# Routing of two top-1 expert layers moved into the layers that feed them

## The chip, the cores and the metric

The kernel runs on one core of a Trainium2 chip. The metric is the device time of one execution in microseconds. TensorE (PE) does the matrix products, VectorE (DVE) and ScalarE (ACT) the elementwise work and all reads of the accumulators, GpSimd (POOL) elementwise work and the indirect DMAs, SyncE (SP) the other DMAs. Each engine runs its own instruction list in order, and waits on semaphores that the others raise.

## What is computed

Six layers work on 2048 rows of 128 numbers (8 sequences of 256 rows): a feed-forward layer F0 (a shared expert and 8 experts of which two are weighted), causal attention A0, F0 again, a top-1 expert layer F1, windowed attention A1, F1 again. The part that matters here is F1, which the reference writes as a sum over masked experts; x is normalised over its 128 numbers first, and half of the result is added to x:

```python
logits = jnp.einsum('bsd,de->bse', x, router_w) + router_b
probs = jax.nn.softmax(logits, axis=-1)
top1 = jnp.argmax(probs, axis=-1)
out = jnp.zeros_like(x)
for i in range(E):
    h = jnp.einsum('bsd,df->bsf', x, w1[i]) + b1[i]
    a, g = jnp.split(h, 2, axis=-1)
    y = jnp.einsum('bsh,hd->bsd', a * jax.nn.sigmoid(g), w2[i]) + b2[i]
    out = out + jnp.where((top1 == i)[..., None], y, 0.0)
```

## The kernel before

The residual x stands in SBUF as 16 tiles of 128 rows; four tiles make a chunk. `phases` is F0, A0, F0, F1, A1, F1, and each engine's program goes through it in that order, so the work of one layer follows the work of the layer before on every engine.

F0 walks over the four chunks j and, in each, nine experts q (`k = 9 j + q`). PE does `up(k+1)`, then odd jobs that are hung on certain q, then `down(k)`; ACT applies Silu between, DVE multiplies (L983, the hidden product) and adds the four result tiles to the residual (L947). DVE's odd jobs are the gates of the next chunk and the statistics of its normalisation, POOL's are the normalised rows (L489), the low halves of split numbers, and, between, the splitting of F1's weights into a high and a low part (L456, L462).

A1 is pipelined over the eight sequences; the last step of it has only one sequence to finish. PE fills its waits there with dummy products (`fill`).

F1 sends each row only through its own expert. It begins when the layer before has ended, with a prologue in series: statistics and normalisation of 16 tiles (`layer_norm`, L840 to L852, with POOL's power at L449), transposition (L1253), router products (L1259), the choice of an expert (`first_of_max`, L1158 to L1163), ranks of the rows by products with ones and a triangle (L1593 to L1600), from that a slot number for every row (L1166 to L1177), sixteen indirect DMAs by POOL (L556) that write the rows into a buffer `xs_dram` in HBM, ordered by expert, and a table with the expert of each block of 128 slots. Then a loop (`slot_tiles`) takes 23 such blocks: SP loads one (L414), PE turns it (L1616), multiplies it by its expert's weights (L1627 to L1629), turns the hidden rows and multiplies again (L1646), DVE adds the bias (L1223), and POOL scatters the result by row number (L583; in the last layer L578, which adds into the output). The blocks are contiguous in `xs_dram`; a block's row numbers come back by a DMA (L775) once all rows are written. Most turns of `slot_tiles` are a hardware loop on every engine. Each POOL put is preceded by a copy of its addresses and two tiny instructions (L562, L572).

Of the kernel before, what the change touches and what calls it, by code (L numbers as in the profile page):

```python
# [10 lines left out]
F32 = mybir.dt.float32  # L11
# [3 lines left out]
U32 = mybir.dt.uint32  # L15
# [61 lines left out]
def macaron(nc, d, out, phases=("F0", "A0", "F0", "F1", "A1", "F1")):  # L77
    ctx = ExitStack()
    with ctx:
# [16 lines left out]
        k128 = sb("k128", [P, E, NT])  # L96
        cols = sb("cols", [P, 4])
        small = sb("small", [2 * E, 3 * 16 + NS + 1])
# [81 lines left out]
        onehot = sb("onehot", [P, NT, E], BF16)  # L180
        ohsum = sb("ohsum", [P, 2, E], BF16)
        gtk = sb("gtk", [P, E, NT])
        ntl = sb("ntl", [P, 3, E])
        spare = sb("spare", [P, 1])
        spare_pool = sb("spare_pool", [P, 2])
        zero8 = sb("zero8", [P, E])
        slotf = sb("slotf", [P, NT])
        slot = sb("slot", [P, NT], U32)
        gtT = sb("gtT", [2 * E, 16])
        ntT = sb("ntT", [2 * E, 1])  # L190
        offT = sb("offT", [2 * E, 2])
        cmpT = sb("cmpT", [2 * E, 2, NS])
        ohT = sb("ohT", [2 * E, NS])
        eid = sb("eid", [1, NS], I32)

        xg = q16[:, 0].rearrange("p g k -> p (g k)")[:, 0:512].bitcast(F32).rearrange("p (a k) -> p a k", a=2)
        ids = sb("ids", [P, NT])
        idf = sb("idf", [P, NS])
        idu = sb("idu", [P, NS], U32)
        unused = sb("unused", [P, NS])  # L200
        rest = sb("rest", [P, NS])
        idt = sb("idt", [P, 2], U32)
        xgh = sb("xgh", [P, 2, P], F32R)
        xgl = sb("xgl", [P, 2, P], F32R)
        ysb = att
        PS = ctx.enter_context(nc.psum_tensor("PS", [P, 8, 512], F32))
# [4 lines left out]
        xs_dram = [nc.dram_tensor(f"xs_dram{k}", [NS * P, P + 1], F32).ap() for k in range(phases.count("F1"))]  # L211
        yt_dram = nc.dram_tensor("yt_dram", [1 + (NT + NS) * P, P], F32).ap()
        ZW = 512
        ZEROED = [(k, lo, min(lo + ZW, NS * (P + 1))) for k in range(len(xs_dram)) for lo in range(0, NS * (P + 1), ZW)]


        k128T = small[:, 0:16]
        tri_incl = small[:, 16:32]
        tri_excl = small[:, 32:48]
        iota_s = small[:, 48:48 + NS]  # L220
        eid_col = small[:, 48 + NS:49 + NS]
# [7 lines left out]
        AT_CWT, AT_BIAS, AT_TURN, AT_LOGITS = 2, 3, 4, 6  # L229
# [5 lines left out]
        def tile_of(x, i):  # L235
# [6 lines left out]
            "const": [(masks, "c_masks"), (tri, "c_tri"), (k128, "c_k128"),  # L242
# [19 lines left out]
        s_zero = sem("zero_ready")  # L262
# [5 lines left out]
            "F1": "ln dln rstd xn tr xt lgt dch oh cnt ntT incl sl ohT eidp eid scat idld unused idf xld0 xld1 trx xh xl up sg h trh hT dn y idt put0 put1 back0 back acc",  # L268
# [33 lines left out]
        def chunk_ready(eng, n, c):  # L302
# [1454 lines left out]
```

## Time and profile before

| | us |
|---|---|
| median of 3 runs | 946.29 |
| the three runs | 945.5, 946.29, 956.17 |
| the profiled execution's own time | 952.25 |
| its span, first to last instruction | 950.5 |
| PE / DVE / ACT / POOL busy in the span | 769.4 / 507.8 / 396.6 / 414.6 |
| mean granted TensorE clock | 0.862 |

The span is what the trace shows; the 1.75 us between it and the execution's own time lie outside of the instructions. Busy times are of one engine each and overlap. A releaser behind an idle time ("<-") is the instruction that ended the wait. A granted clock of 1.00 is TensorE's 2.4 GHz, 0.50 is 1.2 GHz.

### The profile page before, as it was taken

What the parts mean: (1) busy time and instruction counts of PE and PEld (TensorE: products, weight loads), DVE (VectorE), ACT (ScalarE), POOL (GpSimd) and SP (SyncE); (2) the same over time, 40 slices, a digit from 0 to 9 for tenths busy, and PEclk for the clock granted to TensorE, in tenths of its full rate; (3) what the DMA queues carried; (4) which work ended last, traced back from release to release, by engine and by line L of the source; (5) the groups of instructions that cost most, each with busy time, mean ns of one, the idle gap of its engine ahead of it and who ended that gap; (6) DMA issues with size and microseconds to landing.
All of it is one profiled execution on the core that took longest, in us unless ns stands there. A gap on an engine that the chain in (4) does not pass through costs nothing.

```text
span 950.5 us, 22292 instructions
## 1 busy us (share of the span) xinstructions
PE 769.4 (81%) x8058; PEld 594.2 (63%) x8059; DVE 507.8 (53%) x1410; ACT 396.6 (42%) x739; POOL 414.6 (44%) x488
## 2 busy tenths in 40 slices
PE   5998969999999979996407885699989997418884
PEld 4787746666676567785406774477767775406763
DVE  4778766677766157778512332656645552403331
ACT  4544316677666534441103332245545552103331
POOL 2445225477666524401561444134534453243555
PEclk9999977799999569998558999679979995559998
DMA  9411100000000010001111111000000001021220
GB/s 313 162 46 70 65 1 2 2 2 2 0 1 2 2 67 23 1 1 67 59 55 28 37 39 54 14 1 3 2 3 3 2 3 46 12 45 27 29 35 8
DMA packets 27494, 31.72 MB, mean 33 GB/s; under 512 B 10905, under 2 KB 21282, under 8 KB 27154
## 3 DMA queue, kind: packets, MB, share of 16 engines
q1 hardware_dynamic: 15824, 24.06, 7.7%
q0 software_dynamic: 5072, 4.68, 2.4%
q10 hardware_dynamic: 6514, 1.81, 0.9%
q8 instruction: 59, 0.97, 0.4%
q14 instruction: 25, 0.20, 0.1%
HBM read 21.77 MB, written 9.21 MB: 33 GB/s over the span
## 4 chain that ended last, share of the span: by engine, by line
PE 63%; DVE 13%; issue 9%; ACT 6%; POOL 4%; DMA 2%; DVEq 1%; POOLq 0%; ACTq 0%
PE PS L1394 6%; PE PS L1308 5%; PE PS L1240 5%; PE PS L1401 4%; PE PS L1241 4%; PE PS L1242 4%; PE PS L1627 4%; PE PS L1485 3%; PE PS L1481 3%; POOL xs_dram L556 3%; PE PS L1423 3%; PE PS L1629 2%; ACT big L790 2%; PE PS L1628 2%; PE PS L1429 2%
## 5 line engine op out<-in xcount | busy, mean ns | idle before, releaser
L537 POOL TENSOR_TENSOR big<-stage,big 128x512 f16<-128x512 f32 x160 | 183.9, 1166 | 140.5 <-ACT stage L718 140.2
L714 ACT ACTIVATE big<-PS 128x512 f16<-128x512 f32 x160 | 96.1, 601 | 46.4 <-PE PS L1458 30.2
L449 POOL TENSOR_TENSOR rstd<-ve,halfpow 128x4 f32<-128x4 f32 (+1 forms) x32 | 28.9, 904 | 179.9 <-DVE ve L1045 65.6
L1075 DVE TENSOR_REDUCE mpad<-PS 128x4 f16<-128x512 f32 x96 | 66.7, 697 | 73.0 <-PE PS L1429 60.5
L718 ACT ACTIVATE stage<-PS 128x512 f32<-128x512 f32 x160 | 96.5, 603 | 2.9 <-POOL big L537 2.9
L1394 PE MATMUL PS<-masksb,identb 128*128 128x512 bf16 x256 | 94.8, 418 | 3.4 <-DVE mpad L1075 0.9
L1308 PE MATMUL PS<-w,big 128*128 128x128 f32 x576 | 80.8, 284 | 10.2 <-DVE big L983 10.2
L1308 PEld LDWEIGHTS PS<-w,big 128*128 128x128 f32 x576 | 73.4, 195 | 21.8 <-DVE big L983 18.1
L700 ACT ACTIVATE stage<-PS 128x512 f16<-128x512 f32 x64 | 38.8, 606 | 112.8 <-PE PS L1242 58.9
L947 DVE SCALAR_TENSOR_TENSOR residual<-PS,cw,residual 128x128 f32<-128x128 f32 x288 | 80.5, 342 | 5.9 <-PE PS L1308 5.9
L983 DVE SCALAR_TENSOR_TENSOR big<-PS,b,big 128x512 f32<-128x512 f32 x72 | 54.0, 750 | 43.9 <-ACT big L664 43.3
L1213 DVE TENSOR_TENSOR big<-PS,big 128x512 f32<-128x512 f32 x46 | 31.8, 692 | 82.9 <-ACT big L790 82.9
L664 ACT ACTIVATE big<-PS,b 128x512 f32<-128x512 f32 x72 | 49.2, 683 | 61.4 <-PE PS L1242 61.3
L790 ACT ACTIVATE big<-PS 128x512 f32<-128x512 f32 x46 | 27.5, 597 | 107.3 <-PE PS L1629 107.3
L1240 PE MATMUL PS<-v1h,w1h 128*128 128x512 f32 x144 | 65.2, 452 | 2.9 <-DVE v1l L970 2.9
L1627 PE MATMUL PS<-v1h,xgh 128*128 x92 | 42.5, 462 | 25.9 <-DVE xgl L1206 25.9
L1075 DVE TENSOR_REDUCE mtmp<-PS 128x4 f32<-128x512 f32 x64 | 43.7, 691 | 32.6 <-PE PS L1423 32.5
L562 POOL TENSOR_TENSOR spare_pool<-halfpow 128x1 f32<-128x1 f32 x88 | 28.9, 328 | 70.9 <-DVE att L1223 69.7
L1242 PE MATMUL PS<-v1l,w1h 128*128 128x512 f32 x144 | 58.8, 408 | 0.0
L1241 PE MATMUL PS<-v1h,w1l 128*128 128x512 f32 x144 | 58.8, 408 | 0.0
L1401 PE MATMUL PS<-masksb,identb 128*128 128x224 bf16 x304 | 55.0, 280 | 0.0
L1240 PE MATMUL PS<-xTh,wqkh 128*128 128x256 f32 x128 | 47.2, 369 | 8.2 <-issue 4.3
(225 smaller groups left out, 1776.2 us busy)
## 6 DMA issues: line engine op xcount, KB each, us to landing
stage<-in_w SPq DMA_DIRECT2D x8, 512.0 KB, 4.2
last_row<-in_w_last SPq DMA_DIRECT2D x8, 512.0 KB, 4.0
q<-xs_dram SPq DMA_DIRECT2D x46, 64.0 KB, 1.9
xs_dram<-mpad SPq DMA_DIRECT2D x10, 256.0 KB, 3.4
v<-in_w SPq DMA_DIRECT2D x1, 2048.0 KB, 8.8
big<-in_wqk SPq DMA_DIRECT2D x2, 512.0 KB, 5.3
out_x<-residual SPq DMA_DIRECT2D x1, 1024.0 KB, 3.9
stage<-in_w ACTq DMA_DIRECT2D x1, 896.0 KB, 8.6
```

The lines of the kernel that those rows point to most:

```text
L537: pool.tensor_tensor(prob16[1][:, at_r, :, :], prob[:, r % 2, :, :], prob16[0][:, at_r, :, :], ALU.subtract).then_inc(s["pl"], 1)
L714: act.activation(prob16[0][:, (NR * par + r) % 8, :, :], sc, ACT.Exp)
L718: act.activation(prob[:, r % 2, :, :], sc, ACT.Exp).then_inc(s["pf"], 1)
L947: dve.scalar_tensor_tensor(out=X[:, tile, :], in0=PS[:, 6 + k % 2, t * P:(t + 1) * P], scalar=cw[:, tile, EXPERT[q]:EXPERT[q] + 1], in1=X[ ...
L1075: dve.tensor_reduce(dst, PS[:, r % 2, :].rearrange("p (g k) -> p g k", g=G), AX.X, ALU.max, negate=True).then_inc(s["mx"], 1)
L1240: pe.matmul(out_, wh, xh, start=True, stop=False)
L1241: pe.matmul(out_, wl, xh, start=False, stop=False)
L1242: return pe.matmul(out_, wh, xl, start=False, stop=stop)
L1308: ins = pe.matmul(PS[:, 6 + k % 2, t * P:(t + 1) * P], hid[:, k % 2, t * P:(t + 1) * P], w2[:, EXPERT[q], :], start=True, stop=True)
L1394: pe.matmul(PS[:, bank, :].rearrange("p (g k) -> p g k", g=G), identb[:], masksb[:, which, :].unsqueeze(1).broadcast_to([P, G, P]), start= ...
L1401: pe.matmul(PS[:, 7, 2 * H * (HD + 1):], identb[:], masksb[:].rearrange("p a c -> p (a c)")[:, 0:512 - 2 * H * (HD + 1)], start=True, stop ...
L1627: pe.matmul(o, xgh[:, par, :], vh[:, bass.ds(at, HID)], start=True, stop=False)
```

## The change

F1's chunks are now prepared one by one inside the layer before, as soon as that layer has finished a chunk. `ROUTED` names the places in the second F0: statistics, transposition, router products, choice, rank and slot numbers of chunks 0 to 2 are hung on places (j, q) of it, and POOL normalises the rows and scatters chunks 0 and 1 there. In A1 the same is done in the last step, for chunks 0 to 2, on `r`, the round of that step. Chunk 3, and what is left of the others, follows at F1's own start.

So that a chunk can be scattered before the counts of all experts are known, `xs_dram` gets a region of 2048 rows per expert, and a row's place is its region plus the count of earlier rows of its expert. The blocks are found by a computed first row (`first_row`), which SP reads into a register for each load (`value_load`). The row number comes along as a 129th column of the loaded block, and DVE makes the put address from it. One buffer serves both F1 layers; it is cleared by eight DMAs of 1 MB from a constant of zeros, in place of twelve of 256 KB and less.

Beside this: `slot_tiles` is written out in full on every engine, without a hardware loop; the copy and the two tiny POOL instructions before each put are gone; the statistics of F0's later chunks move to F0's start, the transposition of the next chunk to q = 3 and the biases to q = 4, a gate step (`without_two`) from q = 8 to q = 0; all eight weight splittings are done in the two F0 layers (the last two were in F1's prologue); the splitting of A1's weights (`attention_weights`) moves from F1's prologue into its slot loop.

```diff
+        ROUTED = {"stats": [(1, 2), (2, 2), (3, 0)], "aggregates": [(1, 3), (2, 3), (3, 1)],
+                  "turn": [(1, 6), (2, 6), (3, 4)], "logits": [(1, 7), (2, 7), (3, 5)],
+                  "choose": [(1, 8), (2, 8), (3, 6)], "rank": [(2, 0), (3, 0), (3, 7)],
+                  "slots": [(2, 1), (3, 1), (3, 8)]}
...
-        def slot_tiles(eng, tasks):
...
+        def slot_tiles(tasks, other={}):
...
+            for t in range(-3, NS + 1):
                 for task, ahead in tasks:
-                    p = (t + ahead) % 2
-                    turn = (t + ahead - p) // 2
-                    if steady:
-                        task((r + turn) * 2 + p, p, r + turn, False)
-                    elif 0 <= t + ahead < NS:
-                        task(t + ahead, p, turn, turn == 0)
...
-            with eng.Fori(lo // 2, hi // 2) as r:
-                step(0, r, True)
-                step(1, r, True)
...
+                    if 0 <= t + ahead < NS:
+                        task(t + ahead, (t + ahead) % 2, (t + ahead) // 2, t + ahead < 2)
+                if t in other:
+                    other[t]()
...
+                        at = sp.value_load(first_row[0:1, i:i + 1], min_val=0, max_val=(E * NT - 1) * P)
                         if not first:
                             sp.wait_ge(s["trx"], NS * m + i - 1)
-                        sp.dma_start(xg[:, par, :], xs_dram[m][bass.ds(i * P, P), 0:P]).then_inc(s[f"xld{par}"], 16)
+                            sp.wait_ge(s["idu"], NS * m + i - 1)
+                        sp.dma_start(xg[:, par, :], xs_dram[bass.ds(at, P), :]).then_inc(s[f"xld{par}"], 16)
...
+            def scatter(n, c):
+                s, m, rows = ph[n], nth[n], rows_of[nth[n]][c]
+                pool.wait_ge(s["idc"], 4 * m + c + 1)
+                if c == 0:
+                    pool.wait_ge(ld["zero"], 16 * ZEROED)
+                pool.wait_ge(s["xn"], 5 * (4 * m + c + 1))
+                pool.wait_ge(s["sl"], 4 * m + c + 1)
+                for t in range(c * CH, (c + 1) * CH):
+                    pool.indirect_dma_start(
+                        out=xs_dram, out_offset=bass.IndirectOffsetOnAxis(ap=slot[:, t:t + 1], axis=0),
+                        in_=rows[:, t - c * CH, :], in_offset=None).then_inc(s["scat"], 16)
...
+                                if is_last(now) and n in feeds:
+                                    if 3 <= r < 6:
+                                        rstd_of(ph[feeds[n]], 4 * nth[feeds[n]] + r - 3, slice((r - 3) * CH, (r - 2) * CH))
+                                    if r == NR - 1:
+                                        scatter(feeds[n], 0)
...
-                        if not first:
-                            pool.wait_ge(s[f"put{par}"], (NTP[par] * m + k) * 16)
-                        elif par == 0:
-                            pool.wait_ge(s["idf"], m + 1)
-                        if not first:
-                            small(0)
-                        pool.tensor_copy(idt[:, par:par + 1], idu[:, bass.ds(i, 1)]).then_inc(s["idt"], 1)
-                        pool.wait_ge(s["idt"], (NS + 1) * m + i + 2)
+                        pool.wait_ge(s["idu"], NS * m + i + 1)
                         pool.wait_ge(s["y"], NS * m + i + 1)
-                        small(1)
...
+            def choose(n, c):
...
+                c_.link(dve.tensor_reduce(top, lg, AX.X, ALU.max))
+                c_.link(dve.tensor_tensor(eq, lg, top.unsqueeze(2).broadcast_to([P, CH, E]), ALU.is_equal))
+                c_.link(dve.tensor_tensor(eq, eq, em8[:, 0:CH, :], ALU.mult))
+                c_.link(dve.tensor_reduce(first, eq, AX.X, ALU.min))
+                c_.link(dve.tensor_tensor(onehot[:, at + 1:at + 1 + CH, :], em8[:, 0:CH, :],
+                                          first.unsqueeze(2).broadcast_to([P, CH, E]), ALU.is_equal))
+                c_.link(dve.tensor_reduce(r8[3][:, CH, :], onehot[:, at:at + 1 + CH, :].rearrange("p t e -> p e t"),
+                                          AX.X, ALU.add))
+                dve.tensor_copy(onehot[:, at + 1 + CH, :], r8[3][:, CH, :]).then_inc(s["oh"], 1)
...
+            def rank(n, c):
...
+                pe.matmul(o, onesb[:], ekb[:].unsqueeze(1).broadcast_to([P, CH, E]), start=True, stop=False,
+                          skip_group_check=True)
+                pe.matmul(o, onesb[:], onehot[:, at:at + 1, :].broadcast_to([P, CH, E]), start=False, stop=False,
+                          skip_group_check=True)
+                for back in range(1, CH):
+                    pe.matmul(o[:, back:CH, :], onesb[:], onehot[:, at + 1:at + 1 + CH - back, :],
+                              start=False, stop=False, skip_group_check=True)
+                pe.matmul(o, trib[:], onehot[:, at + 1:at + 1 + CH, :], start=False, stop=True,
+                          skip_group_check=True).then_inc(s["rk"], 1)
...
+                    row_stats(n, 3)
+                    row_aggregates(n, 3)
+                    if m:
+                        row_numbers(n, 3)
+                        row_slots(n, 2)
+                    normalised_rows(n, 3)
+                    choose(n, 3)
+                    row_slots(n, 3)
```

POOL's list at the end of the second F0 and the start of the first F1. Before (the last chunk's rows of F0, then F1's prologue; the DMA is the scatter):

```order
L489 TENSOR_SCALAR xn<-residual,mv,rstd 128x128 x4
L492 TENSOR_TENSOR v1l<-xT,v1h 128x512
L449 TENSOR_TENSOR rstd<-ve,halfpow 128x4 x4
L546 TENSOR_TENSOR router_w<-router_w,router_last 128x8
L547 TENSOR_SCALAR b_all<-b_all 128x1024
L456 TENSOR_TENSOR stage<-stage,last_row 128x1024
L462 TENSOR_TENSOR v1l<-stage,v1h 128x1024
L556 DMA xs_dram<-xn,slot 2944x129 x16
```

Now (the first of its rows is the low half of F0's last chunk; the last two stand in F1):

```order
L559 TENSOR_TENSOR wqkl<-xT,wqkh 128x512
L500 TENSOR_TENSOR stage<-stage,last_row 128x1024
L532 DMA xs_dram<-xn,slot 16384x129 x4
L506 TENSOR_TENSOR v1l<-stage,v1h 128x1024
L493 TENSOR_TENSOR rstd<-ve,halfpow 128x4
L518 MEMSET xn 128x4
L520 TENSOR_SCALAR xn<-residual,mv,rstd 128x127 x4
L532 DMA xs_dram<-xn,slot 16384x129 x4
L605 TENSOR_SCALAR b_all<-b_all 128x1024
L493 TENSOR_TENSOR rstd<-ve,halfpow 128x4
L532 DMA xs_dram<-xn,slot 16384x129 x8
```

Eight of the sixteen scatter DMAs moved ahead of F0's end, and the power for the last chunk (the second L493) is the first thing that POOL does in F1.

POOL's list at the end of A1 and the start of the last F1. Before (L537 is the low part of the attention's probabilities):

```order
L527 TENSOR_TENSOR residual<-residual,bp 128x256
L537 TENSOR_TENSOR big<-stage,big 128x512 x16
L449 TENSOR_TENSOR rstd<-ve,halfpow 128x4 x4
L556 DMA xs_dram<-xn,slot 2944x129 x16
```

Now (L647 is that low part):

```order
L637 TENSOR_TENSOR residual<-residual,bp 128x256
L647 TENSOR_TENSOR big<-stage,big 128x512 x12
L493 TENSOR_TENSOR rstd<-ve,halfpow 128x4
L647 TENSOR_TENSOR big<-stage,big 128x512
L493 TENSOR_TENSOR rstd<-ve,halfpow 128x4
L647 TENSOR_TENSOR big<-stage,big 128x512
L493 TENSOR_TENSOR rstd<-ve,halfpow 128x4
L647 TENSOR_TENSOR big<-stage,big 128x512 x2
L532 DMA xs_dram<-w,slot 16384x129 x8
L493 TENSOR_TENSOR rstd<-ve,halfpow 128x4
L532 DMA xs_dram<-stage,slot 16384x129 x4
L532 DMA xs_dram<-xn,slot 16384x129 x4
```

Three of the four powers moved between the low parts, and the power of the last chunk now stands behind eight scatter DMAs.

DVE's list at the end of A1. Before (L1092 and L1094 divide the last sequence's result, L1125 adds its projection, the rest is the start of F1):

```order
L1092 RECIPROCAL rec<-PS 128x32
L1094 TENSOR_TENSOR att<-PS,rec 128x256
L1125 TENSOR_TENSOR residual<-PS,residual 128x256
L1151 COPY xn<-ids 128x16
L1152 MEMSET xn 128x16
L840 BN_STATS stats<-residual 128x6 x4
L843 BN_AGGR mv<-stats 128x2 x4
```

Now (L966 to L974 are the choice for chunk 2, L983 to L986 slot numbers of chunks 0 and 1):

```order
L985 TENSOR_REDUCE slotf<-r 128x4
L986 CAST slot<-slotf 128x4
L966 TENSOR_REDUCE r<-PS 128x4
L967 TENSOR_TENSOR r<-PS,r 128x32
L968 TENSOR_TENSOR r<-r,em 128x32
L969 TENSOR_REDUCE r<-r 128x4
L970 TENSOR_TENSOR onehot<-em,r 128x32
L972 TENSOR_REDUCE r<-onehot 128x8
L974 CAST onehot<-r 128x8
L1234 RECIPROCAL rec<-PS 128x32
L1236 TENSOR_TENSOR att<-PS,rec 128x256
L983 TENSOR_TENSOR r<-PS,onehot 128x32
```

The slot numbers of chunk 0 and the choice for chunk 2 now stand ahead of the division that ends A1.

## Rows read from the trace of the kernel before

**Rows 1.** Windows: stretch, length, busy PE, PEld, DVE, ACT, POOL, clock, DMA share, GB/s.
```profile
445.30:499.50 54.20, 12.13 (x73) 11.41 (x73) 23.03 (x82) 5.45 (x7) 32.69 (x26) 0.51 0.26 80
803.20:849.20 46.00, 12.21 (x73) 11.33 (x73) 15.49 (x80) 2.39 (x4) 19.52 (x20) 0.50 0.15 49
```

**Rows 2.** Timeline, first prologue: start, length, engine, line, operation, idle before, releaser.
```profile
444.13 1.13 DVE L947 SCALAR_TENSOR_TENSOR residual<-PS,cw,residual 128x128 f32<-128x128 f32 x4 [0.22 <-PE PS L1308]
...
446.94 1.03 POOL L449 TENSOR_TENSOR rstd<-ve,halfpow 128x4 f32<-128x4 f32 x1 [34.45 <-DVE ve L845]
...
448.16 1.11 DVE L852 TENSOR_SCALAR xn<-residual,mv,rstd 128x127 f32<-128x127 f32 x4
...
474.90 0.17 DVE L1177 CAST slot<-slotf 128x16 uint32<-128x16 f32 x1
...
499.49 0.45 PE L1616 MATMUL PS<-ident,q 128*128 128x128 f32 x1 [22.36 <-DMA q<-xs_dram]
```

**Rows 3.** Timeline, end of A1 and second prologue.
```profile
802.80 0.42 DVE L1125 TENSOR_TENSOR residual<-PS,residual 128x256 f32<-128x256 f32 x1 [2.47 <-PE PS L1567]
...
807.39 1.09 PE L1253 MATMUL PS<-ident,xn 128*128 128x128 f32 x4 [4.62 <-DVE xn L852]
...
808.51 0.60 ACT L768 ACTIVATE xT<-PS 128x512 f32<-128x512 f32 x1 [7.02 <-PE PS L1253]
...
810.62 1.72 PE L1259 MATMUL PS<-router_w,xT 128*128 128x8 f32 x8
...
825.73 1.05 POOL L556 DMA_INDIRECT xs_dram<-xn,slot  x1 [13.57 <-DVE slot L1177]
...
844.75 0.96 POOL L556 DMA_INDIRECT xs_dram<-xn,slot  x1 [0.31 <-issue]
...
849.16 0.44 PE L1616 MATMUL PS<-ident,q 128*128 128x128 f32 x1 [21.82 <-DMA q<-xs_dram]
```

**Rows 4.** Timeline of PE, second F0: the gate's router products of a chunk.
```profile
414.94 0.95 PE L1283 MATMUL PS<-gate_w,xT 128*128 128x8 f32 x8
```

**Rows 5.** Timeline of DVE, second F0: two linked small operations.
```profile
426.07 0.17 DVE L926 TENSOR_REDUCE r<-r 128x4 f32<-128x32 f32 x1
426.27 0.18 DVE L927 RECIPROCAL r<-r 128x4 f32<-128x4 f32 x1
```

**Rows 6.** Waits, second F0: who waited for whom, us in total, times, longest.
```profile
PEld PS L1308 <- DVE big L983: 8.2, 10, 1.1
```

**Rows 7.** Timeline: one DVE operation beside POOL's work, and the same without.
```profile
465.46 2.43 POOL L456 TENSOR_TENSOR stage<-stage,last_row 128x1024 f32<-128x1024 f32 x1
...
465.73 2.31 DVE L867 TENSOR_TENSOR r<-r,em 128x128 f32<-128x128 f32 x1
...
819.96 0.29 DVE L867 TENSOR_TENSOR r<-r,em 128x128 f32<-128x128 f32 x1
```

**Rows 8.** Timeline of PE, slot loops: the first product of a block.
```profile
519.65 0.50 PE L1627 MATMUL PS<-v1h,xgh 128*128 x1 [0.34 <-DVE xgl L1206]
...
575.63 0.50 PE L1627 MATMUL PS<-v1h,xgh 128*128 x1 [0.36 <-DVE xgl L1206]
...
855.65 0.79 PE L1627 MATMUL PS<-v1h,xgh 128*128 x1 [2.02 <-DVE xgl L1206]
...
860.71 0.49 PE L1627 MATMUL PS<-v1h,xgh 128*128 x1 [1.06 <-DVE xgl L1206]
...
871.09 0.49 PE L1627 MATMUL PS<-v1h,xgh 128*128 x1 [0.43 <-DVE xgl L1206]
...
929.05 0.50 PE L1627 MATMUL PS<-v1h,xgh 128*128 x1 [0.36 <-DVE xgl L1206]
...
932.47 0.49 PE L1627 MATMUL PS<-v1h,xgh 128*128 x1 [0.33 <-DVE xgl L1206]
```

**Rows 9.** Timeline, end of the last layer: the last result and its put.
```profile
940.36 0.29 DVE L1223 SCALAR_TENSOR_TENSOR att<-PS,b_all 128x128 f32<-128x128 f32 x1 [2.38 <-DMA out_x<-att,idt]
...
942.21 1.56 POOL L578 DMA_INDIRECT out_x<-att,idt  x1 [0.53 <-issue]
```

More of the change, by code:

```diff
@@ new lines, in row_stats, with row_aggregates @@
+            def row_stats(n, c):
+                s, m = ph[n], nth[n]
+                chunk_done(dve, n, c)
+                ln = Chain(dve, s["dln"], 2 * CH * (4 * m + c))
+                for t in range(c * CH, (c + 1) * CH):
+                    ln.step(dve.bn_stats(stats[:, t, :], X[:, t, :]))
+            def row_aggregates(n, c):
+                s, m = ph[n], nth[n]
+                ln = Chain(dve, s["dln"], 2 * CH * (4 * m + c) + CH)
+                ln.wait()
+                for t in range(c * CH, (c + 1) * CH):
+                    ln.step(dve.bn_aggr(mv[:, t, :], stats[:, t, :]))
+                ln.wait()
+                dve.tensor_scalar(ve[:, c * CH:(c + 1) * CH], mv[:, c * CH:(c + 1) * CH, 1], EPS, None, ALU.add)\
+                   .then_inc(s["ln"], 1)
@@ L1227, in _ @@
                     dve.wait_ge(s_router, 2)
-                    slot_tiles(dve, [(hidden, 1), (low, 2), (result, -1)])
+                    other = {}
+                    if n in ready_in and n + 1 < len(phases):
+                        other = {4: lambda: attention_weights_scaled(ready_in[n]),
+                                 8: lambda: attention_weights_low(ready_in[n])}
+                    slot_tiles([(hidden, 1), (low, 2), (result, -1)], other)
                     if n != LAST:
@@ new lines, in route @@
+            def route(n, c):
+                s, m = ph[n], nth[n]
+                if c == 0:
+                    pe.wait_ge(ld["f1"], 16 * len(LOADS["f1"]))
+                    pe.wait_ge(s_router, 1)
+                else:
+                    pe.wait_ge(s["oh"], 4 * m + c)
+                pe.wait_ge(s["xt"], 4 * m + c + 1)
+                for t in range(CH):
+                    at = LOGIT_COLS.start + t * E
+                    ins = pe.matmul(PS[:, LOGIT_BANK[m], at:at + E], turned_of[m][c % 2][:, t * P:(t + 1) * P], router_w[:],
+                                    start=True, stop=True)
+                ins.then_inc(s["lgt"], 1)
@@ L1594, in _ @@
[L1594 to L1601 removed]
+                    if m:
+                        rank(n, 2)
@@ L1608, in _ @@
+                    pe.matmul(tab[:, 64:64 + NS], ends[:], ohT[:], start=True, stop=True).then_inc(s["eidp"], 1)
+                    pe.wait_ge(s["eid"], 2 * (m + 1))
                     pe.wait_ge(s_stage_l, E)
```

537 lines of the change are left out of this document (313 added, 224 removed).

## The prediction

> **What bounds the kernel now.** I read the windows first, one for each stage, then the timeline of the stages that stood out, then the waits of the stage that takes over the work. The windows name two stretches in which no engine is busy for long [rows 1]: 54.20 us after the second F0, in which PE works 12.13 us, and 46.00 us after A1, with 12.21 us of PE. The reader is to see that the sum of all engines there is small and that each is idle for most of it: this is a chain, one engine at a time. These are the prologues of the two F1 layers.
>
> The timeline shows the chain. The second F0 ends with its last addition at 444.13 + 1.13 = 445.26; the first block of rows reaches PE at 499.49, so 54.2 us [rows 2]. After A1 it is 802.80 + 0.42 = 803.22 to 849.16, so 45.9 us [rows 3]. In the second, about 22 us are normalising, routing and ranking (to 825.73), 20.0 us the sixteen scatters (825.73 to 844.75 + 0.96), and 3.45 us the way from the last scatter's end over landing and load to PE. One scatter follows another every (844.75 - 825.73)/15 = 1.27 us. The first prologue is longer since POOL still splits weights there, and DVE waits for it [rows 7].
>
> **The part that stays at the front of F1.** One chunk of four is left. Its chain, from the end of the layer before: statistics until POOL's power begins 1.68 us, power 1.03, 0.19 to the rows, rows 1.11 [rows 2]; transposition 1.09, copy 0.60, router products 1.72 [rows 3]; the choice, seven linked operations at 0.20 us each (426.27 - 426.07) [rows 5], 1.4; the rank's six small products, taken as 0.5, between 0.3 and the 1.72 of the router's eight; three linked operations for the slots, 0.6. That is 9.9 us, and eight handovers between engines at 0.1 each make it 10.7. Then four scatters, 3 x 1.27 + 0.96 = 4.8, and 3.45 to PE. New there is SP's register read of the first row. No row shows one on SP; I bound it by 0 and by the 1.03 us of POOL's power, the longest of the small operations here, and take 0.5, near the small DVE operations with a handover on both sides. The sum is 19.5 us. The table of blocks runs beside the scatters and needs less than their 4.8 us by the same 0.20 us a step. The Trainium skill, "DMA: Bandwidth & Descriptors", section "Latency and other measured facts", gives such a `tensor_load` a floor of about 600 ns; by it the sum would be 19.6; no row here shows it.
>
> **First F1: 54.2 - 19.5 = 34.7 us less.** POOL is free when the chunk's power is due: its last work in F0 is a scatter and one scaling. The scatter of chunk 2 (5.1 us) fits between that power and the slots of chunk 3, 7 us later.
>
> **A1's end and the second F1.** A1's last step takes on three chunks. PE pays three times transposition and router products at the slower level, 3 x (1.09 + 1.72), and two ranks, 9.4 us in a step in which it already fills its time with dummies; DVE's choice for chunk 2 (1.4) stands ahead of the division that ends A1, part of it beside a rank. I take 10 us later for A1's end, between 5 (at the faster level the router products take 0.95 [rows 4], not 1.72 [rows 3]) and 13. Then POOL is the queue to watch: chunk 0's slots come about 5 us before A1's new end, so its four scatters fill these 5 us, chunk 1's four take 5.1 us more, and the power of chunk 3 stands behind them. It begins 5.1 instead of 1.68 us after the end, so this prologue takes 19.5 + 3.4 = 22.9. The gain is 45.9 - 22.9 - 10 = 13.0 us, between 5 and 20.
>
> **The second F0 pays.** Each of three chunks adds on PE a transposition (half of 1.09 at the full clock, 0.55), router products of the gate's size, 0.95 [rows 4], and a rank at 0.25: 5.2 us in all. DVE gets three times statistics, choice and slots (1.5 + 1.4 + 0.6), 10.5 us. PE there is mostly ahead: it waits for DVE's hidden product ten times, 8.2 us in the layer [rows 6]. The statistics that leave q = 0 for F0's start take some of these waits along; the choice at q = 8 brings similar ones. I take 2 us off for the former (0 to 6) and 1.5 on for the latter (0 to 10.5, if nothing of DVE's work is hidden), so +4.7. The first F0 has only the former: -2.
>
> **Slot loops.** In the hardware loop a block takes (575.63 - 519.65)/16 = 3.50 us in the first and (929.05 - 871.09)/16 = 3.62 us in the last layer; written out, 932.47 - 929.05 = 3.42 [rows 8]. Sixteen blocks each: 1.3 + 3.2 = 4.5 us less (0 if the loop instructions aren't what costs). From the last result to its put pass 942.21 - 940.65 = 1.56 us, of which 0.53 are issue [rows 9]; the copy and tiny instructions are the rest. As a put waits for the result, and the result for the put two before, I take 1 us for the first layer's end and 1.5 for the last: -2.5 (0 to -4).
>
> **At nothing.** The clearing of the buffer is larger, but runs during A0, where little else uses the DMA queues; without that cover it would delay chunk 0's first scatter only. The splitting of A1's weights in the slot loop hides behind a block's PE products; uncovered it is 1 or 2 us of DVE. The two weight splittings more in F0 are on POOL, whose work there has a chunk's time of slack; late, they would hold ACT, and with it PE.
>
> **Sum.** -34.7 - 13.0 + 4.7 - 2 - 4.5 - 2.5 = -52.0. Against the profiled execution's own 952.25 this gives 900.3; that execution lies 6.0 above the median of the runs, 946.29, and the same difference from the median gives 894. I predict 894.
>
> **Rivals.**
> - *The POOL queue eats the second layer's gain.* For it: four engines hand on small pieces in A1's last step, and every wait of PE delays the sequence that ends A1. Against: in A1 POOL has little else. The 13 us go: 907. Chance 0.12.
> - *The chunks come too late in F0*, so that the change doesn't do what it says: POOL's list there is long, and each of its waits holds all behind it. If the scatters of two more chunks remain at F0's end, 8 x 1.27 = 10 us: 904; with PE waiting for POOL's rows at a chunk's border, 910. Against: the places in `ROUTED` leave several q between. Chance 0.10.
> - *DVE and POOL block one another.* A DVE operation of 0.29 us took 2.31 and ended with POOL's 2.43 us one that had begun before it [rows 7]: 2.0 us lost. The change puts POOL's long operations beside DVE's choices. If four of the operations in a chunk's choice and slots met one, 3 x 4 x 2.0 = 24 us in F0: 918. The Trainium skill, "SBUF — State Buffer", section "SBUF: two separate sides", says that the two engines share a port pair as an exclusive lock, taken by a DVE operation with two SBUF inputs or in a two-port mode. By that rule the trace agrees, 2.31 against 0.29. Against the full price: most of the new operations read an accumulator or reduce, and POOL waits often. Chance 0.10.
> - *Slower: TensorE stays at the lower clock in the slot loops.* Both prologues run at 0.50 [rows 1], and the loop begins so: two first products lay 860.71 - 855.65 = 5.06 us apart, not 3.42 [rows 8]. If what brought the clock back in both loops failed now, 42 of 46 blocks would pay 1.64 us, 69 us: 963. It decides from 32 slow blocks on (52/1.64). Against: the loops' products are the same, denser if anything. Chance 0.02.
> - *More than forecast*: the last step of A1 hides its additions and the borders in F0 gain. 8 to 18 us: 876 to 886. Chance 0.14.
>
> **How the numbers follow.** The forecast, 886 to 902, has the remaining 0.52. The range 877 to 915 takes in the forecast, the first two rivals, nearly all of the last and part of the third, and leaves out about 0.18. A difference of 2%, 19 us, is about what a measurement of this kernel can tell from none. Faster by more means below 927: all cases but the lower clock and what I haven't thought of, 0.95. Within 2% 0.03, slower 0.02.
>
> **What would show it.** The two stretches between the layer before and the first block: about 20 and 23 us. The second F0 about 5 us longer, with PE's waits for the hidden product near 8 us. A1's end some 10 us later, with DVE's choices ahead of the division. Blocks at 3.42 us. Wrong would be: DVE operations of 2 us beside POOL in F0, PE waiting for POOL's rows at a chunk's border, or a power of chunk 3 that waits in POOL's queue longer than 5 us.

## The result and the profile after

The changed kernel takes 894.37 us (median of 4 runs, 891.78 to 898.7) against 945.89 before, a ratio of 0.9487 with a 95% interval of 0.9408 to 0.9567. The ratio takes the means of the fast runs, 894.8 and 943.2; the slow run of 956.17 before, and one of 1221.18 (granted clock 0.537) among six later runs of the changed kernel, are left out of it and of the comparisons below. The forecast was 894. The profiled execution took 892.43, its span is 890.6, its mean granted clock 0.898.

The stages are cut at the last addition to the residual of a layer (for the first F1 at the addition of its first chunk, with which A1 begins; the other three end 3.9 us later before and after) and at the first turned block of an F1. Beside the first trace of each kernel stands the second one, from the experiments.

| us | before | before, 2nd | after | after, 2nd | forecast of the change |
|---|---|---|---|---|---|
| first F0 | 119.8 | 121.4 | 118.8 | 118.7 | -2 |
| A0 | 212.6 | 205.7 | 205.8 | 206.4 | 0 |
| second F0 | 112.9 | 112.9 | 118.3 | 119.9 | +4.7 |
| first F1, prologue | 54.2 | 54.3 | 20.3 | 20.4 | -34.7 |
| first F1, blocks | 95.0 | 97.4 | 94.1 | 94.2 | -2.3 |
| A1 | 208.8 | 206.0 | 213.6 | 216.6 | +10 |
| second F1, prologue | 45.9 | 46.3 | 24.1 | 24.1 | -23.0 |
| second F1, blocks | 101.3 | 101.1 | 95.6 | 95.8 | -4.7 |
| span | 950.5 | 945.2 | 890.6 | 896.1 | -52.0 |

Windows of the changed kernel for the two prologues; the columns are those of [rows 1]:

```profile
442.80:463.20 20.40, 4.51 (x30) 3.66 (x30) 6.89 (x40) 0.60 (x1) 8.87 (x9) 0.57 0.23 81
770.90:794.90 24.00, 4.49 (x29) 3.61 (x29) 7.44 (x44) 0.60 (x1) 13.30 (x14) 0.50 0.24 85
```

They answer to [rows 1]: 54.20 and 46.00 us there. PE's work in them fell from 12 to 4.5 us, POOL's from 32.69 and 19.52 to 8.87 and 13.30. Both are still chains.

Timeline of the first prologue after, which answers to [rows 2]:

```profile
441.72 1.12 DVE L1075 SCALAR_TENSOR_TENSOR residual<-PS,cw,residual 128x128 f32<-128x128 f32 x4
...
444.52 1.04 POOL L493 TENSOR_TENSOR rstd<-ve,halfpow 128x4 f32<-128x4 f32 x1 [8.75 <-DVE ve L943]
...
453.17 0.17 DVE L986 CAST slot<-slotf 128x4 uint32<-128x4 f32 x1
...
454.15 0.96 POOL L532 DMA_INDIRECT xs_dram<-xn,slot  x1 [3.47 <-DVE slot L986]
...
457.94 0.96 POOL L532 DMA_INDIRECT xs_dram<-xn,slot  x1 [0.30 <-issue]
461.28 16.87 SPq L457 DMA_DIRECT2D q<-xs_dram  x6
...
463.18 0.45 PE L1817 MATMUL PS<-ident,q 128*128 128x128 f32 x1 [6.91 <-DMA q<-xs_dram]
```

POOL is idle when the power is due, and the slots of chunk 3 are written at 453.34, 10.5 us after the layer's end (the sum had 10.7). Then come 0.81 us until the first scatter, 4.75 for the four, and 4.28 to PE.

Timeline of A1's end and the second prologue after, which answers to [rows 3]:

```profile
765.68 0.17 DVE L986 CAST slot<-slotf 128x4 uint32<-128x4 f32 x1
...
766.70 1.05 POOL L532 DMA_INDIRECT xs_dram<-w,slot  x1 [9.31 <-DVE slot L986]
...
767.21 0.35 DVE L1234 RECIPROCAL rec<-PS 128x32 f32<-128x32 f32 x1
...
770.49 0.42 DVE L1269 TENSOR_TENSOR residual<-PS,residual 128x256 f32<-128x256 f32 x1 [1.96 <-PE PS L1769]
...
772.34 0.17 DVE L943 TENSOR_SCALAR ve<-mv 128x4 f32<-128x4 f32 x1
...
776.61 1.04 POOL L493 TENSOR_TENSOR rstd<-ve,halfpow 128x4 f32<-128x4 f32 x1
...
786.21 0.96 POOL L532 DMA_INDIRECT xs_dram<-xn,slot  x1 [3.47 <-DVE slot L986]
...
789.99 0.96 POOL L532 DMA_INDIRECT xs_dram<-xn,slot  x1 [0.30 <-issue]
793.06 37.05 SPq L457 DMA_DIRECT2D q<-xs_dram  x12
...
794.97 0.45 PE L1817 MATMUL PS<-ident,q 128*128 128x128 f32 x1 [6.63 <-DMA q<-xs_dram]
```

Here POOL is the queue: the statistics of chunk 3 are there at 772.51, the power starts at 776.61, when eight scatters have been issued. The reader should also see that POOL then waits 3.47 us for the slots of chunk 3.

First products of two blocks, and the last result with its put (which answer to [rows 8, 9]):

```profile
853.52 0.49 PE L1828 MATMUL PS<-v1h,xgh 128*128 x1 [0.33 <-DVE xgl L1352]
...
856.93 0.49 PE L1828 MATMUL PS<-v1h,xgh 128*128 x1 [0.33 <-DVE xgl L1352]
...
881.24 0.29 DVE L1369 SCALAR_TENSOR_TENSOR att<-PS,b_all 128x128 f32<-128x128 f32 x1 [1.55 <-PE PS L1847]
882.39 1.56 POOL L669 DMA_INDIRECT out_x<-att,idu  x1 [0.30 <-issue]
```

A block takes 3.41 us, and the put starts 0.86 us after the result instead of 1.56.

### The profile page after: what moved, and what is told of

The parts are those of the page before. It is cut to its first block, busy times and chain, and to the rows that moved or that the text cites. A ratio compares the mean times of both kernels' runs of the same rounds, so it can differ in the third digit from the quotient of the medians.

```text
span 890.6 us, 21924 instructions
## 1 busy us (share of the span) xinstructions
PE 751.6 (84%) x8080; PEld 582.3 (65%) x8080; DVE 523.7 (59%) x1506; ACT 395.5 (44%) x740; POOL 398.5 (45%) x369
## 4 chain that ended last, share of the span: by engine, by line
PE 64%; DVE 16%; issue 8%; ACT 7%; DMA 2%; POOL 1%; POOLq 0%; DVEq 0%; SPq 0%; ACTq 0%
PE PS L1588 6%; PE PS L1488 5%; PE PS L1390 5%; PE PS L1391 4%; PE PS L1392 4%; PE PS L1595 4%; PE PS L1828 4%; DVE big L1361 3%; PE PS L1679 3%; PE PS L1675 3%; PE PS L1617 3%; ACT big L882 3%; PE PS L1830 3%; PE PS L1829 3%; PE PS L1623 2%
## 5 line engine op out<-in xcount | busy, mean ns | idle before, releaser
L647 POOL TENSOR_TENSOR big<-stage,big 128x512 f16<-128x512 f32 x160 | 183.8, 1165 | 132.1 <-ACT stage L821 132.0
L817 ACT ACTIVATE big<-PS 128x512 f16<-128x512 f32 x160 | 96.2, 601 | 38.2 <-PE PS L1652 23.8
L1588 PE MATMUL PS<-masksb,identb 128*128 128x512 bf16 x256 | 90.5, 400 | 4.6 <-ACT stage L821 1.6
L1488 PEld LDWEIGHTS PS<-w,big 128*128 128x128 f32 x576 | 72.4, 193 | 21.6 <-DVE big L1113 16.4
L803 ACT ACTIVATE stage<-PS 128x512 f16<-128x512 f32 x64 | 38.8, 607 | 106.4 <-PE PS L1392 57.2
L493 POOL TENSOR_TENSOR rstd<-ve,halfpow 128x4 f32<-128x4 f32 (+1 forms) x32 | 28.1, 878 | 109.0 <-DVE ve L1187 63.5
L669 POOL DMA_INDIRECT out_x<-att,idu x23 | 35.9, 1561 | 57.1 <-DVE att L1369 56.1
L1217 DVE TENSOR_REDUCE mtmp<-PS 128x4 f32<-128x512 f32 x64 | 43.6, 691 | 28.5 <-PE PS L1617 28.4
L1828 PE MATMUL PS<-v1h,xgh 128*128 x92 | 42.9, 466 | 20.4 <-DVE xgl L1352 20.4
L674 POOL DMA_INDIRECT yt_dram<-att,idu x23 | 22.5, 979 | 70.2 <-DVE att L1369 70.2
L1847 PE MATMUL PS<-v,big 128*128 x368 | 49.0, 276 | 1.9 <-DVE att L1369 1.4
L1847 PEld LDWEIGHTS PS<-v,big 128*128 128x128 f32 x368 | 44.7, 192 | 2.8 <-issue 2.8
## 6 DMA issues: line engine op xcount, KB each, us to landing
xs_dram<-in_c_zero SPq DMA_DIRECT2D x8, 1032.0 KB, 20.7
```

The lines of the kernel that those rows point to most:

```text
L647: pool.tensor_tensor(prob16[1][:, at_r, :, :], prob[:, r % 2, :, :], prob16[0][:, at_r, :, :], ALU.subtract).then_inc(s["pl"], 1)
L817: act.activation(prob16[0][:, (NR * par + r) % 8, :, :], sc, ACT.Exp)
L1217: dve.tensor_reduce(dst, PS[:, r % 2, :].rearrange("p (g k) -> p g k", g=G), AX.X, ALU.max, negate=True).then_inc(s["mx"], 1)
L1488: ins = pe.matmul(PS[:, 6 + k % 2, t * P:(t + 1) * P], hid[:, k % 2, t * P:(t + 1) * P], w2[:, EXPERT[q], :], start=True, stop=True)
L1588: pe.matmul(PS[:, bank, :].rearrange("p (g k) -> p g k", g=G), identb[:], masksb[:, which, :].unsqueeze(1).broadcast_to([P, G, P]), start= ...
L1828: pe.matmul(o, xgh[:, par, :], vh[:, bass.ds(at, HID)], start=True, stop=False)
```

## The experiments

Each starts from the changed kernel if nothing else is said. A time is the median of 4 to 6 runs (`e8_before_again` has one); where a stage is named, its time comes from the trace. The kernel before, run beside each group of experiments, had medians of 943 to 951 us, so a few us between runs of different groups are read from the stages and not from the times.

**One side undone.** `e1_a1_in_front` takes A1 out of `feeds`, and the second F1 prepares all chunks at its front, one after another; `e2_f0_in_front` does the same for the second F0 and the first F1 (with accumulator banks of their own for transposed rows and logits).

```diff
-        feeds = {n - 1: n for n, kind in enumerate(phases) if kind == "F1"}
+        feeds = {n - 1: n for n, kind in enumerate(phases) if kind == "F1" and phases[n - 1] == "F0"}
...
+                        for c in range(4):
+                            rstd_of(s, 4 * m + c, slice(c * CH, (c + 1) * CH))
+                        for c in range(4):
+                            scatter(n, c)
```

> The changed kernel, but A1's last step routes nothing; the second F1 does all four chunks at its front, chunk by chunk. Theory (the gain of the second F1 is scatters and choices that run beside A1's end, at a price in A1's end): A1's end comes 9.8 us earlier than in the changed kernel, and its prologue grows from 24.1 to about 40 us (about 15 to the first slots, sixteen scatters of 1.27 = 20, 3.9 to PE), so 6 us slower than the changed kernel, about 900. Rival (most of the gain is the chunkwise order inside F1, in which scatters overlap the choices of later chunks, and A1's end eats the rest): prologue about 34, time about 894 or below.

Measured: 901.0 us. A1 from the addition of its sixth step to its end takes 28.9 us instead of 38.2, so its end is 9.3 earlier; the prologue takes 38.4 instead of 24.1. Timeline, A1's end and the first turned block:

```profile
763.29 0.42 DVE L1278 TENSOR_TENSOR residual<-PS,residual 128x256 f32<-128x256 f32 x1 [2.48 <-PE PS L1790]
...
802.12 0.44 PE L1846 MATMUL PS<-ident,q 128*128 128x128 f32 x1 [11.03 <-DMA q<-xs_dram]
```

So doing three chunks in A1 is worth 14.3 - 9.3 = 5.0 us. The front that prepares all four chunks one after another takes 38.4, where the kernel before took 45.9: 7.5 us come from the new front of F1 itself, which goes chunk by chunk, with scatters beside later choices. Theory and rival both hold a part.

> The changed kernel, but the second F0 routes nothing; the first F1 does all four chunks at its front. The reordering inside F0 (statistics at the start, other places) stays. Theory (the routed work of PE, 5.2 us, is the whole price in F0): the second F0 is back at 113 us (118.3 in the changed kernel), the first F1's prologue grows from 20.3 to about 40, so 14 us slower than the changed kernel, about 908. Rival (the reordering costs F0, not the routing): the second F0 stays near 118, and the kernel comes at about 914.

Measured: 907.87 us; the prologue is 38.8, the second F0 116.2. Timeline, the second F0's end and the first turned block:

```profile
440.81 1.13 DVE L1097 SCALAR_TENSOR_TENSOR residual<-PS,cw,residual 128x128 f32<-128x128 f32 x4 [0.22 <-PE PS L1522]
...
480.76 0.45 PE L1859 MATMUL PS<-ident,q 128*128 128x128 f32 x1 [11.52 <-DMA q<-xs_dram]
```

Preparing chunks in F0 is worth 38.8 - 20.3 = 18.5 us, paid with 2.1; the other 15.4 of the 33.9 come from the front itself (54.2 to 38.8), which is chunkwise now and has no weight split in it. But F0 did not go back to 112.9, and it is not at 118.3 either: neither theory holds. Waits of PE's weight loads for the hidden product in the second F0, in the changed kernel and in this one (columns as in [rows 6]):

```profile
PEld PS L1488 <- DVE big L1113: 7.8, 10, 2.2
```

```profile
PEld PS L1522 <- DVE big L1135: 12.6, 10, 2.5
```

Before, it was 8.2 [rows 6]. Without the routed work, F0 has more of these waits than the kernel before. With it they are shorter and the layer is only 2.1 us longer, so most of the routed products fall into them. Two DVE comparisons of this run point at what makes them:

```profile
367.74 1.90 DVE L1070 TENSOR_TENSOR r<-r,r 128x32 f32<-128x32 f32 x1
...
394.24 1.90 DVE L1070 TENSOR_TENSOR r<-r,r 128x32 f32<-128x32 f32 x1
```

Each takes 0.19 us elsewhere and stands here beside one of POOL's weight splits. With a third of 0.89 and an addition of 1.61 (else 0.17), the stretched operations hold 5.6 of the 5.8 us by which DVE is busier in this layer than in the kernel before (88.70 and 82.88), where no such operation is stretched. This is taken up below.

**The loop and the copies.** `e3_hardware_loop` brings the hardware loop back on SP, PE, ACT and DVE (the splitting of A1's weights then stands in the written-out turns ahead of it); `e4_copies_before_puts` stays written out but brings POOL's copy and tiny instructions back.

```diff
+            with eng.Fori(lo // 2, hi // 2) as r:
+                turn_of(0, r, True)
+                turn_of(1, r, True)
```

```diff
+                        if not first:
+                            pool.wait_ge(s[f"put{par}"], (NTP[par] * m + k) * 16)
+                            small(0)
+                        pool.tensor_copy(idt[:, par:par + 1], idu[:, i:i + 1]).then_inc(s["idt"], 1)
```

> The changed kernel with the hardware loop back in the slot loops of SP, ACT, DVE and PE; POOL stays written out, without its copies. Theory (the loop is what a block cost more): blocks at 3.50 to 3.62 us instead of 3.42, sixteen per layer, so 1.3 + 3.2 = 4.5 us slower than the changed kernel, about 899. Rival (POOL's copy and tiny instructions ahead of each put were the cost): blocks stay at 3.42, 894.

Measured: 898.02 us. Timeline of PE, first products of blocks in the last layer:

```profile
824.06 0.49 PE L1843 MATMUL PS<-v1h,xgh 128*128 x1 [0.45 <-DVE xgl L1367]
...
827.68 0.49 PE L1843 MATMUL PS<-v1h,xgh 128*128 x1 [0.53 <-DVE xgl L1367]
...
831.21 0.49 PE L1843 MATMUL PS<-v1h,xgh 128*128 x1 [0.45 <-DVE xgl L1367]
```

3.62 and 3.53 in turn, 3.575 on average; the first F1's results lie 3.50 apart. The stages of blocks are 1.3 and 2.5 us longer. So it is the loop that makes a block cost more.

> The changed kernel, written out, with the copy of the addresses and the two tiny POOL instructions back ahead of each put. Theory (the hardware loop was the cost of a block): blocks stay at 3.42 us, only the last put of each layer comes later, by under 1 us each: 895. Rival (the copies were the cost): blocks at 3.5 to 3.6 us, about 899.

Measured: 898.86 us. Blocks are at 3.44, as the theory had it; yet the last layer's blocks take 2.6 us more, not under 1. Timeline of its end:

```profile
885.37 0.18 POOL L667 TENSOR_TENSOR spare_pool<-halfpow 128x1 f32<-128x1 f32 x1 [0.66 <-DMA out_x<-att,idt]
885.42 0.29 DVE L1381 SCALAR_TENSOR_TENSOR att<-PS,b_all 128x128 f32<-128x128 f32 x1 [3.15 <-DMA out_x<-att,idt]
...
889.29 1.56 POOL L681 DMA_INDIRECT out_x<-att,idt  x1 [0.52 <-issue]
```

The last result but one waits 3.15 us for the landing of the put two before, and the last put starts 1.54 us after its result instead of 0.86. So the rival's time came out, but not its mechanism. By stages the loop costs 3.8 us (1.3 and 2.5) and the copies 3.1 (0.5 and 2.6); the forecast had 4.5 and 2.5.

**POOL's queue in the second F1.** `e5_rank_early` moves one rank on PE. `e6_power_between` also issues the power of chunk 3 after two of chunk 1's scatters and moves the choice for chunk 2 behind A1's division. `e7_two_in_front` routes chunk 2 in F1 instead of in A1's last step, and has the power ahead of all of chunk 1's scatters.

```diff
-                                if r == 7:
+                                if r == 6:
                                     rank(into, 0)
```

```diff
-                        scatter(n, 1)
+                        scatter(n, 1, range(0, 2))
                     rstd_of(s, 4 * m + 3, slice(3 * CH, NT))
+                    if m:
+                        scatter(n, 1, range(2, CH))
...
                             row_slots(feeds[n], 1)
+                            choose(feeds[n], 2)
```

```diff
-                                if r in (5, 6, 7):
-                                    route(into, r - 5)
+                                if r in (5, 6):
+                                    route(into, r - 5)
...
+                        turn_normalised(n, 2)
+                        route(n, 2)
                     turn_normalised(n, 3)
```

> The changed kernel with one line moved on PE: in A1's last step the rank of chunk 0 stands behind the router products of chunk 1 (r = 6) and not behind those of chunk 2 (r = 7). Theory (POOL's queue sets the second F1's prologue: chunk 0's and 1's scatters stand ahead of the power of chunk 3): scatters of chunk 0 begin at 763.9 instead of 766.7 in the profiled execution's terms, the power of chunk 3 2.4 us earlier, and the first slots come 2.4 us earlier; about 892. Rival (chunk 3's own chain of choice and rank sets it): prologue as before, 24.1.

Measured: 893.11 us. The prologue is 22.6 and A1's last two steps 37.5: together 2.1 us less than the 62.3 of the changed kernel.

> As the run before, and beside it POOL's power for chunk 3 stands after two of chunk 1's four scatters, and DVE's choice for chunk 2 behind the division that ends A1. Theory (POOL's queue, and DVE's choice ahead of the division): A1's end 1.3 us earlier; power of chunk 3 at once when its statistics are there; last scatter starts 5.3 us earlier than in the changed kernel; about 889. Rival (PE's products at the lower clock set A1's end, not DVE's order): A1's end as in the changed kernel, 890 to 892.

Measured: 893.15 us. Prologue 20.7, last two steps 36.8: together 4.8 less, 1.5 of it in A1. The median shows less of it than the trace.

> As the run before, but chunk 2 is transposed, routed and ranked at the front of the second F1, not in A1's last step (its normalisation stays), and the power of chunk 3 stands ahead of all of chunk 1's scatters. Theory (three chunks' products at the lower clock are what makes A1's end late, 3.3 us for each, while POOL has eight scatters to do anyway): A1's end 3.3 us earlier than in the changed kernel, the second prologue 22, in all 5.7 us less: 889. Rival (a second chunk in front makes the chain longer than the queue): prologue 26 or more, 892 or above.

Measured: 889.63 us. Prologue 22.3, last two steps 34.3: together 5.8 less. Timeline of POOL: first scatter, power, first scatter of chunk 2, last scatter:

```profile
764.40 1.03 POOL L532 DMA_INDIRECT xs_dram<-w,slot  x1 [6.75 <-DVE slot L990]
...
769.25 1.04 POOL L493 TENSOR_TENSOR rstd<-ve,halfpow 128x4 f32<-128x4 f32 x1
...
775.67 0.96 POOL L532 DMA_INDIRECT xs_dram<-stage,slot  x1 [0.30 <-issue]
...
784.50 0.95 POOL L532 DMA_INDIRECT xs_dram<-xn,slot  x1 [0.30 <-issue]
```

POOL is never idle between the first and the last: (784.50 - 764.40 - 1.04) / 15 = 1.27 us per scatter, so it sets the prologue from its first scatter on. The same kernel again, beside the changed kernel and with more runs:

> The changed kernel once more, as the measure for the two kernels beside it: about 894, its second prologue 24.1 and A1 from its sixth step's addition to its end 38.3 us, as in its first trace.

Measured: 892.47 us (median of five runs); prologue 24.1, last two steps 38.2.

> Chunk 2 at the front of the second F1, rank of chunk 0 early, power of chunk 3 ahead of chunk 1's scatters, again beside the changed kernel. Theory (POOL's queue): 5.8 us below the changed kernel, as in its first trace. Rival (the gain in the trace is lost in other stages): within 2 us of it.

Measured: 887.46 us, 5.0 below the changed kernel; prologue 22.2, last two steps 34.3, so 5.8 in the trace once more. The intervals of the two ratios to the kernel before overlap (0.9320 to 0.9416, and 0.9364 to 0.9468), so the 5.8 us rest on the stages, in which both traces of either kernel agree.

`e11_queue_filled` starts the queue earlier:

```diff
+                                if r == 6:
+                                    rank(into, 0)
                                 if r in (5, 6):
                                     route(into, r - 5)
```

> As e10, and the rank of chunk 0 stands ahead of the router products of chunk 1, its slots ahead of the choice for chunk 1, the power of chunk 3 between chunk 1's scatters. Theory (with two chunks in front POOL is busy from its first scatter to its last, so its start sets the end): the first scatter starts 2.9 us earlier against A1's end, the prologue is 20 instead of 22.3, 8 us below the changed kernel in all. Rival (then chunk 3's slots are late instead): prologue 22.

Measured: 888.22 us, 4.3 below the changed kernel. Prologue 21.1, last two steps 34.3, so 6.9 in the trace. POOL:

```profile
759.84 1.03 POOL L532 DMA_INDIRECT xs_dram<-w,slot  x1 [3.76 <-DVE slot L990]
...
773.04 0.96 POOL L532 DMA_INDIRECT xs_dram<-stage,slot  x1 [2.04 <-DVE slot L990]
...
781.88 0.95 POOL L532 DMA_INDIRECT xs_dram<-xn,slot  x1 [0.30 <-issue]
```

The first scatter starts 5.9 us ahead of A1's end and not 2.9, but now POOL waits 2.04 us for the slots of chunk 2: two thirds of the 3.0 are lost again. The two medians do not tell it from `e10_two_in_front`.

**The clock in A0.** The first trace of the kernel before had 212.6 us in A0, all twelve traces with the changed code (this one and the experiments) 205.0 to 207.5. `e8_before_again` is the kernel before without an edit.

> The kernel before, for a second trace. Theory (when the clock comes back in A0 and A1 is chance from execution to execution): A0 somewhere between 204 and 213 us, not 212.6 again. Rival (the change brings the clock back earlier, about 40 us after A0's start instead of 60): A0 at 212 to 213 us again, where five executions of changed kernels had 205.8 to 207.4.

Measured: 947.01 us, A0 in 205.7. Windows from 160 to 180 us, first trace and this one:

```profile
160.00:180.00 20.00, 19.60 (x225) 13.23 (x220) 10.16 (x18) 8.71 (x17) 9.67 (x10) 0.66 0.00 1
```

```profile
160.00:180.00 20.00, 19.31 (x284) 13.47 (x283) 14.37 (x29) 13.83 (x29) 14.02 (x13) 1.00 0.01 3
```

The columns are those of [rows 1]. The granted clock was 0.66 there in the one, a mean of both levels, and 1.00 in the other; over all of A0 it was 0.86, and 0.90 in the second trace and in the changed kernel's first. So A0's 6.8 us between the two first traces are not the change's.

**DVE and POOL in F0.** `e12_no_overlap` is `e11_queue_filled` with a DVE comparison moved in both F0, and chunk 2's statistics moved in the first.

```diff
                         if q == 0:
                             if j:
                                 without_two(j)
-                            chosen(j)
                         if q == 1:
+                            chosen(j)
                             weights(j)
```

> As e11, and in both F0 layers DVE's comparison that marks the chosen experts (`chosen`) moves from q = 0 to q = 1, away from POOL's low half of a weight split, and in the first F0 the statistics of chunk 2 stand behind the first hidden product, away from POOL's 4.0 us subtraction of the first weights. Theory (DVE and POOL hold one another up; in the changed kernel's F0 layers that stretched a comparison of 0.19 us to 1.90 and 0.67, and an addition of 0.17 us to 3.50): the second F0 takes 116.2 us instead of 118.3, the first about 2 less than 118.7, in all 4 below e11: 884. Rival (PE's waits for the hidden product come from the order of DVE's list, whoever is late): both layers as they were, 888.

Measured: 884.25 us, with a ratio of 0.9402 to the kernel before beside it (0.9348 to 0.9455). `e11_queue_filled`, with 888.22 us, had 0.9369 beside its own (0.9325 to 0.9413), so the times do not show a gain, and the spans of the two traces, 883.4 and 882.6, do not either; what can be read are the stages. Timelines of the changed kernel, DVE and POOL: in the first F0, and in the second.

```profile
14.69 4.00 POOL L565 TENSOR_TENSOR w1l<-stage,w1h 128x1792 fp32r<-128x1792 f32 x1 [6.03 <-ACT w1h L756]
```

```profile
15.21 3.50 DVE L1018 TENSOR_SCALAR ve<-mv 128x4 f32<-128x4 f32 x1
18.63 0.74 DVE L1113 SCALAR_TENSOR_TENSOR big<-PS,b,big 128x512 f32<-128x512 f32 x1
```

```profile
364.72 2.37 POOL L506 TENSOR_TENSOR v1l<-stage,v1h 128x1024 fp32r<-128x1024 f32 x1 [9.15 <-ACT v1h L718]
```

```profile
365.23 1.90 DVE L1048 TENSOR_TENSOR r<-r,r 128x32 f32<-128x32 f32 x1
367.06 0.73 DVE L1113 SCALAR_TENSOR_TENSOR big<-PS,b,big 128x512 f32<-128x512 f32 x1
```

In each pair the DVE operation ends when POOL's does (18.71 and 18.69, 367.13 and 367.09), and the hidden product for which PE waits comes behind it. Without POOL beside it the first takes 0.17 and the second 0.19. In `e12_no_overlap` the comparison of the same chunk, in DVE's timeline:

```profile
367.90 0.35 DVE L1052 TENSOR_TENSOR r<-r,r 128x32 f32<-128x32 f32 x1
...
393.21 1.00 DVE L1052 TENSOR_TENSOR r<-r,r 128x32 f32<-128x32 f32 x1
```

The second line is the next chunk's, which took 0.19 in its old place and now stands beside a split. The four comparisons take 1.70 us instead of 2.94, PE's weight loads wait 5.0 us for the hidden product instead of 7.8, and the second F0 takes 116.3 us (116.2 expected). The first F0 gained only 0.3, counted from PE's first transposition (108.5 instead of 108.8): there the moved statistics stand ahead of the second hidden product instead, and PE waits for that (2.37 us). So the second F0 came as the theory had it, and the first as the rival had it: there the order of DVE's list counts. In the second F0 the comparisons became 1.24 us shorter and the layer 2.0; the comparison's new place changes DVE's order too, so how much of the 2.0 us is the overlap alone isn't separated.

## Why the prediction was right

**First F1** (-34.7; measured -33.9). Chain and cover held: POOL was idle when the power was due. Left out of the sum were the 0.81 us between the slots and the first scatter. From the last scatter's end to PE 4.28 and 4.02 us passed in the two layers, against 3.45 before [rows 3]. SP's register read, taken as 0.5, stands in the trace of the changed kernel (shortest, median and longest in ns, then the first and last start):

```profile
L453 SPq TENSOR_LOAD <-first_row x46: 262/271/472, 460.3 to 864.3; - x46
```

Ahead of the first load of a layer it took 0.47 and 0.27 us, and with the range check and the address behind it 1.0 and 0.7 us passed from its start to the load (460.3 to 461.28, 792.4 to 793.06). The Trainium skill, "DMA: Bandwidth & Descriptors", section "Latency and other measured facts", has about 600 ns as the floor of a `tensor_load`; this trace does not agree with it, all 46 reads are shorter.

**A1's end and second F1** (+10 and -23.0; measured +9.8 and -22.0). From the sixth step's addition to A1's end 38.2 us passed in both traces after, 28.5 and 28.4 before. The power of chunk 3 began 5.70 us after the end (5.1 forecast), behind eight scatters as written. `e1_a1_in_front` shows both terms by undoing them; `e5_rank_early` and `e7_two_in_front` show that the queue sets the prologue. The rival that POOL's queue eats the whole gain did not come.

**Second F0** (+4.7; measured +5.5, in the second trace +7.0). In the second trace the granted clock fell to 0.50 once more for 3.4 us in the layer's first chunk; nine other traces with this F0 had 118.0 to 118.5 us. The size was right, its parts were not. The step that failed is "I take 2 us off for the former": the new places saved no waits, they are 7.8 us after and 8.2 before, and 12.6 with nothing routed. With nothing routed the layer took 116.2, 3.4 more than before, with one comparison stretched to 1.90 us twice. The two weight splittings more in this layer, put at nothing, are not free either: the layer before had two splits and no stretched operation of DVE, this one has four, and three stretched operations (1.61, 1.90 and 0.67 us). Whether the added splits or the new places on DVE brought them together isn't separated. The routed work came on top with 2.1 net, although it gives PE 5.8 us more to do (106.86 busy in place of 101.04): most of it fell into waits. So the third rival, DVE and POOL blocking one another, did happen, with the 2 us operations that the prediction named as a sign of being wrong, but not where it was put: the choices took 0.17 to 0.23 us an operation, with POOL idle beside them in F0, and what was caught were comparisons and an addition beside the weight splits. The Trainium skill, "SBUF — State Buffer", section "SBUF: two separate sides", describes such a lock for a DVE operation with two SBUF inputs or in a two-port mode; the stretched comparison, with two inputs, ends with POOL's operation and agrees with it. The addition has one input, and no run shows its mode.

**First F0** (-2; measured -1.8). Counted from PE's first transposition, to take out the arrival of the input: 110.6 and 110.9 before, 108.8 after. What the moved statistics gave was held down by the 3.50 us addition ahead of the first hidden product; moving them again gained only 0.3.

**Blocks and puts** (-4.5 and -2.5, which is -2.3 and -4.7 for the two layers; measured -2.0 and -5.5 as means of two traces). `e3_hardware_loop` and `e4_copies_before_puts` show the two causes apart: loop 1.3 + 2.5, copies 0.5 + 2.6.

**What the gain is made of.** The steps' sizes held, but the prediction credits the work that moved out of F1 with nearly all of it. The two runs with everything in front show that 15.4 and 7.5 us of the two prologues' gains come from the new front (its order, and in the first F1 the weight splits that left it), and that moving the chunks ahead nets 16.4 (18.5 - 2.1) and 5.0.

**The sum.** The stages without A0 and the first six steps of A1 add up to -48.1 in the two first traces and -50.5 in the two second ones, against -52. The other 11.7 of the 59.8 us between the first spans are A0 and the first part of A1 (180.3 to 175.3 us), where the clock came back later in the first trace of before (57 and 36 us after their starts, 30 and 28 after the change). The forecast took the 6.0 us by which that execution lay above the median off both kernels, with no row for their cause. The medians, 51.5 apart, hold some of the clock's chance as well, and the means that the ratio takes are 48.4 apart. That 894 was hit to half a us is partly luck.

## What to carry to other kernels

When a serial prologue is split into chunks and moved into the layer before, cost it from both ends: the part that stays (here a chain of 10.5 us plus four scatters and a load) and the queue that the moved part fills. Each scatter holds POOL for 1.27 us, so a small operation of the critical chain must stand ahead of those that can wait, and the queue must start as early as its first input is there. Operations of 0.2 us on DVE took 0.7 to 3.5 here when a long POOL operation had begun just before; look for small operations that end together with a large one on the other engine.

## What was not expected of the hardware

The clock's return after A0's start differed between executions of the same kernel by some 27 us (57 and 30 us after the start), with A0 6.8 us longer in the one (212.6 against 205.7). A hardware loop over four engines cost 0.08 us a block in one layer and 0.16 in the other, though the two loops run the same products. A read of one number from SBUF into a register of SyncE took 0.26 to 0.47 us.
